# Attention: where two output products and the score tiles stand in the order of a head pair

**Profile.** One profiled execution on the slowest core, in us unless ns is written; L12 is line 12 of the kernel. 1 busy time (PEld: TensorE's weight loads), 2 busy tenths in 40 slices (PEclk: granted clock), 3 DMA queues, 4 the chain that ended last, 5 costly groups with the idle time before them and its releaser, 6 DMA issues.

```text
span 2012.0 us, 33107 instructions
## 1 busy us (share of the span) xinstructions
PE 1760.4 (87%) x10294; PEld 1475.8 (73%) x10294; DVE 1357.4 (67%) x2831; ACT 996.1 (50%) x2011; POOL 648.6 (32%) x666
## 2 busy tenths in 40 slices
PE   3577777888999899999999799999999987999997
PEld 1344444777788788888888678888888875878876
DVE  6667555788756666666666666666666664888887
ACT  3445343555333656566555466566565651333332
POOL 6133336334333322222222232232222211343442
PEclk9888887899999999999999899999999997999998
DMA  3000010100101000000000010000000001010001
GB/s 100 1 1 1 1 43 18 48 15 7 19 1 23 22 22 21 0 21 21 21 5 15 15 30 22 0 21 21 21 21 0 5 1 47 17 32 16 16 1 42
DMA packets 59855, 37.68 MB, mean 19 GB/s; under 512 B 16537, under 2 KB 56705, under 8 KB 59777
## 3 DMA queue, kind: packets, MB, share of 16 engines
q1 hardware_dynamic: 59776, 36.71, 6.5%
HBM read 34.60 MB, written 2.10 MB: 18 GB/s over the span
## 4 chain that ended last, share of the span: by engine, by line
PE 71%; DVE 15%; ACT 5%; issue 4%; DVEq 3%; POOL 1%; ACTq 0%; DMA 0%; POOLq 0%
PE psum L52 13%; PE psum L53 12%; PE psum L54 12%; PE psum L1611 6%; PE psum L1624 3%; PE psum L1601 3%; PE psum L1603 3%; PE psum L1602 3%; PE psum L1625 3%; PE psum L1632 3%; DVE table_leaves L579 2%; DVE mamba_conv_sum L1117 2%; DVE mamba_mixed L1139 1%; ACT attn_probs L1677 1%; DVE attn_pt_lo L1719 1%
## 5 line engine op out<-in xcount | busy, mean ns | idle before, releaser
L1763 POOL TENSOR_SCALAR attn_probs<-attn_probs,attn_inverse 128x128 f32<-128x128 f32 (+7 forms) x256 | 192.4, 752 | 578.6 <-DVE attn_inverse L1727 577.8
L1672 ACT ACTIVATE attn_pt_hi<-psum 128x512 fp32r<-128x512 f32 (+3 forms) x384 | 184.2, 485 | 216.9 <-PE psum L1611 214.9
L1719 DVE TENSOR_TENSOR attn_pt_lo<-psum,attn_pt_hi 128x512 fp32r<-128x512 f32 (+3 forms) x384 | 210.4, 552 | 67.7 <-ACT attn_pt_hi L1672 65.5
L1677 ACT ACTIVATE attn_probs<-attn_probs,attn_neg_max 128x128 f32<-128x128 f32 (+7 forms) x256 | 197.9, 773 | 99.8 <-DVE attn_neg_max L1723 99.5
L1611 PE MATMUL psum<-ident,attn_probs 128*128 128x128 f32 x1152 | 190.4, 277 | 33.9 <-DVE attn_pt_lo L1719 18.8
L1723 DVE CUSTOM_DVE_ANT_0 attn_probs<-psum,attn_mask 128x128 f32<-128x128 f32 (+7 forms) x256 | 192.5, 753 | 17.7 <-PE psum L1603 10.0
L1624 PE MATMUL psum<-attn_pt_hi,attn_v_hi 128*128 128x512 f32 (+3 forms) x384 | 161.9, 422 | 26.2 <-DVE attn_pt_lo L1719 19.4
L1611 PEld LDWEIGHTS psum<-ident,attn_probs 128*128 128x128 f32 x1152 | 137.9, 142 | 55.8 <-DVE attn_pt_lo L1719 24.9
L2039 POOL TENSOR_TENSOR moe_hid_lo<-moe_hidden,moe_hid_hi 128x512 fp32r<-128x512 f32 x64 | 83.0, 1297 | 196.4 <-ACT moe_hid_hi L2012 196.4
L1601 PE MATMUL psum<-attn_k_hi,attn_q_hi 128*128 128x512 f32 (+3 forms) x384 | 133.8, 349 | 2.6 <-DVE attn_neg_max L1723 2.5
L1625 PE MATMUL psum<-attn_pt_lo,attn_v_hi 128*128 128x512 f32 (+3 forms) x384 | 134.3, 350 | 0.0
(11 more groups left out here) (329 smaller groups left out, 5239.3 us busy)
## 6 DMA issues: line engine op xcount, KB each, us to landing
attn_qkv_raw<-in_L_attn_W_Q_dram SPq DMA_DIRECT2D x32, 128.0 KB, 2.2
attn_qkv_raw<-in_L_attn_W_K_dram SPq DMA_DIRECT2D x32, 128.0 KB, 2.4
attn_qkv_raw<-in_L_attn_W_V_dram SPq DMA_DIRECT2D x32, 128.0 KB, 2.5
attn_wo_raw<-in_L_attn_W_O_dram SPq DMA_DIRECT2D x16, 256.0 KB, 2.9
moe_gu_raw<-_L_ffn_gate_up_proj_dram SPq DMA_DIRECT2D x8, 512.0 KB, 3.8
x_in<-_attn_hidden_states_dram SPq DMA_DIRECT2D x4, 512.0 KB, 5.5
x_tok<-_attn_hidden_states_dram SPq DMA_DIRECT2D x4, 512.0 KB, 6.1
moe_down_raw<-in_L_ffn_down_proj_dram SPq DMA_DIRECT2D x8, 256.0 KB, 4.0
```

Source lines behind the costliest of these rows:

```text
L1677: act.activation(probs_view(e), probs_view(e), ACT.Exp, bias=stat(neg_max, e), scale=-1.0, accum_out=stat(sums, e)).then_inc(exp_done, 1)
L1719: dve.tensor_tensor(lo, work_view(e), hi.bitcast(F32), ALU.subtract).then_inc(work_done, 1)
```

**Timings so far.**

| what | before |
|---|---|
| median of three runs | 2011.61 us |
| the profiled execution, own time | 2013.73 us |
| its span | 2012.0 us |
| TensorE (PE) busy | 1760.4 us (87%) |
| VectorE (DVE) busy | 1357.4 us (67%) |
| ScalarE (ACT) busy | 996.1 us (50%) |
| GpSimd (POOL) busy | 648.6 us (32%) |
| chain that ended last: PE | 71% of the span |
| 726.6 to 1120.0 us (attention, first sequence): PE busy | 371.38 of 393.40 us, granted clock 1.00 |
| 1180.0 to 1620.0 us (attention, second sequence): PE busy | 415.48 of 440.00 us, granted clock 0.99 |

**Task.**

```python
q = einsum('bpd,hde->bphe', x, W_Q) + b_Q        # k and v likewise
scores = einsum('bqhe,bkhe->bhqk', q, k) / sqrt(128)
scores = where(causal, scores, -100000.0)
attn = softmax(scores, axis=-1)
z = einsum('bkhe,bhqk->bqhe', v, attn)
out = einsum('bqhe,hed->bqd', z, W_O) + b_O
```

**Change tried.** The last two output products of a pair are taken out of its end and put into the next section, one behind its first transposition and one behind the second. The section "last" has its outputs 0 and 1 at chunks 18 and 20, and 2 and 3 at its end. The first pass of the loop becomes a section of its own, "start", that has no output products of a pair before it. The score tiles of each half stand at chunks 0, 1, 2, 3, 5, 6, 8 and 9, where they stood at 0, 2, 3, 5, 6, 8, 9 and 11. The split of W_O stands at chunk 7 (before: 3, in "last" 1), and waits until the outputs of the pair before have read the old one.

```diff
-            score_at = {0: 0, 2: 1, 3: 2, 5: 3, 6: 4, 8: 5, 9: 6, 11: 7}
+            score_at = {0: 0, 1: 1, 2: 2, 3: 3, 5: 4, 6: 5, 8: 6, 9: 7}
...
-            splits = {1: 3} if last else {0: Q, 1: K, 2: V, 3: 3}
+            splits = {7: 3} if last else {0: Q, 1: K, 2: V, 7: 3}
+            own_outputs = {18: 0, 20: 1} if last else {}
...
-            turn(0)
-            turn(1)
+            for c in range(HALF):
+                turn(c)
+                if kind != "start":
+                    output(HALF + c, 0)
...
-                    add("split", ("w",), m=splits[c])
+                    add("split", ("w",), m=splits[c], free=n["work"] if splits[c] == 3 else 0)
...
+                if c in own_outputs:
+                    output(own_outputs[c], 3)
             if late:
                 events.append(dict(late, what="invert"))
-            if not last:
-                values()
-            for t in range(QT // 2):
-                add("output", ("work",), t=t)
+            if last:
+                for t in range(HALF, QT // 2):
+                    output(t, 4)
+            else:
+                for t in range(QT // 2):
+                    values(t)
+                for t in range(HALF):
+                    output(t, 3)
...
-    sections = {kind: section(kind) for kind in ("first", "body", "last")}
+    sections = {kind: section(kind) for kind in ("first", "start", "body", "last")}
...
-                pe.wait_ge(z_done, 1 + counts.at("z", 4))
-                pe.wait_ge(w_split, counts.at("w", 1 if kind == "last" else 4))
+                pe.wait_ge(z_done, 1 + counts.at("z", e["need_z"]))
+                pe.wait_ge(w_split, counts.at("w", (1 if kind == "last" else 4) if e["need_z"] > 0 else 0))
...
-                act.wait_ge(work_ready, counts.at("work", 0))
+                act.wait_ge(work_ready, counts.at("work", e["free"]))
```

More of the change, by code:

```diff
@@ L1351, in project, with values, output @@
                     for m in (Q, K) for half in range(HALF)]
-        def values():
-            for t in range(QT // 2):
-                add("values", ("work", "hi"), t=t)
+        def values(t):
+            add("values", ("work", "hi"), t=t)
+        def output(t, z):
+            add("output", ("work",), t=t, need_z=z)
         def score(h, t, need):
@@ L1362, in section @@
             for m in (Q, K, V):
-                add("split", ("w",), m=m)
+                add("split", ("w",), m=m, free=0)
             for h in range(2):
@@ L1432, in sections_of @@
         for b in range(BATCH):
-            for kind in ("first", "body", "last"):
+            for kind in ("first", "start", "body", "last"):
                 events, n = sections[kind]
                 if kind == "body":
-                    with engine.Fori(0, PAIRS - 1) as i:
+                    with engine.Fori(0, PAIRS - 2) as i:
                         counts.i, counts.per = i, n
                         for e in events:
-                            handle(e, counts, b, kind, i)
+                            handle(e, counts, b, kind, i + 1)
                     counts.i = None
-                    counts.passed(n, PAIRS - 1)
+                    counts.passed(n, PAIRS - 2)
                 else:
                     for e in events:
-                        handle(e, counts, b, kind, 0 if kind == "first" else PAIRS - 1)
+                        handle(e, counts, b, kind, PAIRS - 1 if kind == "last" else 0)
                     counts.passed(n)
@@ L1547, in sync @@
             counts.passed(sections["first"][1])
-            with sp.Fori(0, PAIRS - 1) as i:
+            load_qkv(1)
+            load_wo(0)
+            counts.passed(sections["start"][1])
+            with sp.Fori(0, PAIRS - 2) as i:
                 counts.i, counts.per = i, sections["body"][1]
-                load_qkv(i + 1)
-                load_wo(i)
+                load_qkv(i + 2)
+                load_wo(i + 1)
             counts.i = None
-            counts.passed(sections["body"][1], PAIRS - 1)
+            counts.passed(sections["body"][1], PAIRS - 2)
             load_wo(PAIRS - 1)
@@ L1768, in attention_stage @@
     n = sections
-    total = BATCH * (n["first"][1]["work"] + (PAIRS - 1) * n["body"][1]["work"] + n["last"][1]["work"])
+    total = BATCH * (n["first"][1]["work"] + n["start"][1]["work"] + (PAIRS - 2) * n["body"][1]["work"] + n["last"][1]["work"])
     return dict(sync=sync, sync_early=sync_early, split_early=split_early, tensor=tensor, scalar=scalar, vector=vector, gpsimd=gpsimd, done=(work_done, total))
```

**Estimate beforehand.** TensorE was taken to bound the kernel in attention, so only its waits count. The terms -10 - 22 + 10 - 1 were put at some -22 us, giving 1990 us, 8 times in 10 between 1979 and 2003.

**Effect.** The edit saved 1.6% of the run time.

The changed kernel takes 1979.51 us (median of four runs, 1977.97 to 1981.39) against 2011.72 us (four runs, 2010.68 to 2011.92): 32.2 us less, a ratio of 0.9841 with an interval of 0.9824 to 0.9858. The prediction was 1990 us, with 8 chances in 10 between 1979 and 2003, so the result lies just inside the range.

The account below looks back on a forecast made before the run.

Parts of the forecast that it names:

- The outputs fill the wait at the head of a pair: Head of a pair: two output products before the first sum remove its 0.72 us wait for a low part, -10 us.
- The wait of 1.35 us is for GpSimd's scaling of the last score tile: Mid-pair, second query group's first transposition: score tile formed at chunk 9, not 11, is ready in time, 16 x 1.35 = -22 us.
- The wait for the x addition stays at 0.86 us: First transposition of a pair: still waits 0.86 us for earlier products to be added to x, the add being no shorter.
- The wait for z_raw grows from 0.37 to some 1.1 us a pair: Sum after the gather: no big score tile covers ScalarE's backlog, so its wait grows, 14 x 0.75 = +10 us.
- The last pairs win 1 to 3 us by outputs laid between their sums: Last pairs, with waits of up to 2.8 us: outputs between sums may win 1 to 3 us; -1 in the sum.
- A removed wait is worth its idle time: Attention on TensorE: only waits count, so removed ones were put down at their idle time, 14 x 0.72 and 16 x 1.35.
- The strongest way to a slower kernel: Chunks 0 to 3, both halves: ScalarE falls behind, 3.2 us a pair against 2.1 saved, about 2027 us; slower by over 0.2%: 0.04.

**Why the prediction was nearly right, and its sum wasn't.**

The forecast was 22 us less (its terms, -10 - 22 + 10 - 1, add up to -23), to 1990 us, in a range from 1979 to 2003; measured were 32.2 us less, 1979.51 us, at the very edge of the range. The direction and both main causes held. The main cause of the outcome is that TensorE, which bounds the attention, waits less in every head pair: a pass of the loop over pairs takes 59.69 us instead of 61.72 us, because the 0.72 us ahead of a pair's first sum and the 1.35 us ahead of the transposition of the second query group are gone. Two small waits grew by 0.32 us together. That the time fell inside the range is in part luck: attention lost 36.5 us, more than the 32.6 us that the lower end allows, and the experts' stage, for which nothing had been put down, took 3.7 us more.

- *The outputs fill the wait at the head of a pair, 14 x 0.72 = 10 us.* Right: in the changed kernel no idle time stands there. With the outputs moved alone a pass took 60.74 us, 0.98 us less. (Twelve of the 14 waits were of 0.72 us, the two in the last pairs of 0.56.)
- *The wait of 1.35 us is for GpSimd's scaling of the last score tile, not for the low part that the profile names; with the tile two chunks earlier it goes.* Right. With the score tiles moved alone it went and a pass took 60.67 us; with the last tile alone put back to chunk 11 the changed kernel took 1993.4 instead of 1979.5 us, and the transposition started 0.14 us after GpSimd's scaling ended and 0.44 us after VectorE's last low part.
- *The wait for the x addition stays at 0.86 us.* Right, 11.9 us over 14 pairs in both kernels.
- *The wait for z_raw grows from 0.37 to some 1.1 us a pair, 14 x 0.75 = +10 us, as no large score tile stands ahead of the gather.* This is the step that was mis-sized most. In the loop z_raw waited 0.46 us, with a new wait of 0.23 us in the transposition ahead of it: 14 x 0.32 = 4.5 us. TensorE still has a transposition, a short sum, the first score tile and another transposition between the end of the projection (746.94) and that sum, which it was ready to start at 748.56 (749.02 less 0.46); these 1.6 us hide most of ScalarE's backlog. In the last pair of each sequence, which has no projection, the wait did grow, by more than was forecast, from 0.74 to 1.81 us, and it was 0.74 us again with the last tile back at chunk 11: 2 x 1.07 = 2.1 us that were in no term. In the loop the 0.23 us come with the tiles (with them moved alone the transposition waited 0.22 us and z_raw stayed at 0.37 us), and the 0.09 us with the outputs (with them moved alone z_raw waited 0.47 us). Why the outputs add this tenth is open.
- *The last pairs win 1 to 3 us by outputs laid between their sums.* Too small by the traces, but not all of it is shown to be the outputs. With the outputs of the last pairs at their end again, and nothing else changed, the last pair of the second sequence was 2.6 us longer, by two waits of 1.28 and 1.24 us. That of the first was 2.5 us longer, with no more idle time and a lower granted clock. The total time moved only 2.2 us, within the scatter of both kernels.
- *A removed wait is worth its idle time.* This was taken as understood and looks too low. Over the five orders of a loop pass that were run, the pass less its idle times is 58.13 and 58.14 us where three waits stand in it, 58.42 and 58.50 us with four, and 58.61 us with five: about 0.24 us for each wait on top of what is shown. The change takes one wait of four away, 14 x 0.24 = 3.4 us more by this estimate.
- *The strongest way to a slower kernel, that ScalarE falls behind in the dense chunks 0 to 3.* Didn't come: no sum there waits in the changed kernel, nor with the score tiles moved alone.

With these sizes the sum is -10 - 22 + 4.5 + 2.1 - 5.1 - 3.4 = -34 us; with the 1.5 us of one slow pass that the trace of before has and the changed one hasn't, it is some -35 us, and the traces show 36.5 us in the attention. By another cut of the traces: twelve full passes gave 12 x 2.03 = 24.4 us, one of them had been 1.5 us longer in the kernel before (63.19 us, with a granted clock of 0.89 in its first 15 us), the last pairs were 5.1 us shorter by where their own outputs stand and by the clock there, and 5.5 us are left for the first pass and the rest of the last one of each sequence, where the same waits went. The experts' stage gave 3.7 us back, so that the time fell by less; why is open (see the end).

**What to carry to other kernels.**

Where one engine bounds a stage and its order is fixed by a list, write down each of its idle times in one pass and ask of each which producer ended last: a name in the profile is only the nearest end; the waits in the code and one entry put back tell. The last large tile of a batch needs the whole chain of engines after it (score, maximum, exponential, inverse, scaling: from the end of the score on TensorE to the scaled tile 4.8 us in the kernel before, 4.4 us in the changed one), so it wants its place that long ahead of its reader; independent products, such as outputs of the pair before, belong where a first result has to travel through other engines. Before you charge a growing wait for a backlog, follow both engines in time to the point where they meet: of the 0.75 us a pair that were forecast here, 0.43 never came in the loop, while the last pairs, with no projection ahead, had 1.07 us.

**What the runs showed that had not been expected.**

A wait seems to cost TensorE more than the idle time ahead of it, by about 0.24 us each over the five orders of a pass (58.13 to 58.61 us of pass less idle time, with three to five waits). The rows show one part of it: in a row of output products a matmul of 128x256 has 0.28 us and the next starts 0.12 us after it (719.41 and 719.53 in the changed kernel), so 0.16 us of each are hidden behind its neighbour, and the first after a wait isn't hidden:

```profile
719.41 0.28 PE L53 MATMUL psum<-attn_wo_lo,attn_z_hi 128*128 128x256 f32 x1
719.53 0.28 PE L54 MATMUL psum<-attn_wo_hi,attn_z_lo 128*128 128x256 f32 x1
```

This first one is hardly longer itself: the first matmul of a sum, 128x512, takes 0.47 to 0.50 us behind a wait, and 0.48 us with none ahead (724.80 in the changed kernel). The other 0.08 us are open, and as the five kernels also differ in their order, the 0.24 us are an estimate. The Trainium skill has the mechanism, in "TensorE: Matmul & The Clock Gate", Part 2: What happens when you issue a matmul: the drain of one matmul overlaps the fill of the next. The Trainium skill adds, in "Perfetto Trace Analysis", Tensor Engine Instruction (MATMUL, LD_WEIGHTS), that the end of a matmul in the profile is estimated from its size. The spacing of 0.12 us under a duration of 0.28 us agrees with the first; no run here can tell how good the estimated ends are, so the 0.24 us may hold a part of that.

Slow passes went together with one of the waits. Where the 0.72 us wait stands at the head of a pair, in the kernel before and in the one with the score tiles moved alone, 4 of 24 full passes were 1.5 us longer: from the sum behind that wait on the granted clock was 0.51 to 0.52 for 3.5 us (1553.60 to 1557.06 us in the kernel before) and 1.00 ahead of it. In the four kernels without that wait none of 48 full passes was. This is one profiled execution of each kernel, so it is not shown that the wait brings the lower clock.

The experts' stage, whose instructions are the same in all kernels, took 344.9 us before and 344.5 us with the score tiles moved alone, but 348.6 us in the changed kernel, 348.4 us with the outputs moved alone, 347.9 us with the last tile put back and 347.5 us with the last pair's outputs at the end: 2.6 to 3.7 us more than before wherever the outputs had been moved. This is one profiled execution of each kernel. The granted clock of the 29.9 us that begin 23.0 us into the stage was 0.71 in the first two and 0.67 to 0.68 in the other four. In the changed kernel 1.8 of the 3.7 us are lost ahead of that stretch: the first product of the experts' layers starts 21.7 us into the stage, before it was 19.9 us, and the granted clock of the first 23 us is 0.69 against 0.78. Here are these stretches in the kernel before (us, busy time of PE, PEld, DVE, ACT and POOL with numbers of instructions, granted clock, DMA share, GB/s):

```profile
1667.10:1690.10 23.00, 13.98 (x63) 8.27 (x64) 14.32 (x48) 6.93 (x12) 6.10 (x5) 0.78 0.27 90
1690.10:1720.00 29.90, 24.68 (x83) 18.18 (x82) 13.78 (x30) 4.79 (x9) 1.29 (x1) 0.71 0.03 11
1720.00:2012.00 292.00, 268.31 (x1496) 231.59 (x1495) 246.33 (x376) 92.95 (x153) 113.22 (x84) 0.97 0.07 21
```

and in the changed kernel:

```profile
1628.70:1651.70 23.00, 13.65 (x59) 7.80 (x60) 13.00 (x41) 7.01 (x12) 6.10 (x5) 0.69 0.21 70
1651.70:1681.60 29.90, 24.68 (x78) 17.81 (x78) 14.02 (x34) 4.45 (x8) 1.29 (x1) 0.67 0.08 26
1681.60:1977.30 295.70, 272.04 (x1505) 235.18 (x1503) 247.70 (x378) 93.43 (x153) 112.78 (x84) 0.96 0.06 21
```

In the same 29.9 us the changed kernel got through 78 matmuls instead of 83 at the lower clock, and had more left for the third stretch. What ahead of the stage sets that clock is open.
